# A chain of six 3x3 convolutions: first far slots of x copied on chip, quadrant copies split between ScalarE and GpSimd, rings resized

**Trace summary.** How to read it: one execution, slowest core, us unless ns; L and a number is a source line. 1 busy time by engine, 2 the same in 40 slices (tenths; PEclk the granted TensorE clock), 3 DMA queues, 4 the chain that set the end, 5 groups by cost and what they waited for, 6 DMA issues and landing times.

```text
span 544.6 us, 23807 instructions; the slowest of 8 cores (540.7 to 544.6 us)
## 1 busy us (share of the span) xinstructions
PE 526.0 (97%) x10816; PEld 369.4 (68%) x10816; DVE 289.2 (53%) x332; ACT 299.0 (55%) x356; POOL 393.7 (72%) x356
## 2 busy tenths in 40 slices
PE   7988899999999999999999999999999999999994
PEld 2343368788888677777777777777777776777551
DVE  0164756557455465645546564454656446664322
ACT  1464456664565656556565655656565565557461
POOL 0357698997778788777888877788877777785630
PEclk9998999999999999999999999999999999999998
DMA  7994533322333332233333322333411111111233
GB/s 226 259 255 112 161 104 91 116 79 82 92 108 119 99 126 94 74 87 120 118 101 120 97 79 81 120 119 91 125 64 41 42 62 41 41 60 61 63 98 117
DMA packets 16372, 56.41 MB, mean 104 GB/s; under 512 B 2224, under 2 KB 2992, under 8 KB 16272
## 3 DMA queue, kind: packets, MB, share of 16 engines
q1 hardware_dynamic: 15984, 54.69, 32.7%
q10 hardware_dynamic: 288, 0.20, 0.2%
HBM read 36.73 MB, written 18.16 MB: 101 GB/s over the span
## 4 chain that ended last, share of the span: by engine, by line
PE 84%; ACT 1%; POOL 0%; DVE 0%; issue 0%; DVEq 0%; ACTq 0%; POOLq 0%
PE ps L337 79%; PE ps L274 5%; ACT hidden L418 1%; POOL far L368 0%; ACT near L447 0%; ACT far L454 0%; DVE near L538 0%; DVE far L538 0%; DVEq L113 0%; ACTq L113 0%; POOLq L366 0%; POOLq L363 0%
## 5 line engine op out<-in xcount | busy, mean ns | idle before, releaser
L337 PE MATMUL ps<-near,w 64*32 64x512 f32 (+1 forms) x4864 | 496.9, 545 | 0.0
L337 PE MATMUL ps<-far,w 64*32 64x512 f32 (+1 forms) x4864 | 485.0, 545 | 8.3 <-POOL far L368 6.1
L368 POOL COPY far<-near 32x1028 f32<-32x1028 f32 x310 | 358.0, 1155 | 130.3 <-ACT near L447 53.3
L337 PEld LDWEIGHTS ps<-far,w 64*32 64x32 f32 x4864 | 197.0, 106 | 86.0 <-issue 16.0
L337 PEld LDWEIGHTS ps<-near,w 64*32 64x32 f32 x4864 | 211.6, 106 | 61.5 <-issue 12.6
L538 DVE SCALAR_TENSOR_TENSOR near<-ps,small_sb,far 128x512 f32<-128x512 f32 x128 | 94.4, 792 | 146.0 <-PE ps L337 146.0
L447 ACT ACTIVATE near<-ps,small_sb 128x1024 f32<-128x1024 f32 x64 | 71.3, 1114 | 108.2 <-PE ps L337 108.2
L538 DVE SCALAR_TENSOR_TENSOR far<-ps,final_bias,far 128x512 f32<-128x512 f32 x64 | 48.5, 816 | 74.2 <-PE ps L337 74.2
L418 ACT ACTIVATE hidden<-large_sb,small_sb 128x512 f32<-128x512 f32 (+40 forms) x128 | 74.0, 653 | 2.0 <-PE ps L274 2.0
L454 ACT ACTIVATE far<-ps,small_sb 128x1024 f32<-128x1024 f32 x64 | 70.8, 1107 | 0.0
L439 ACT ACTIVATE near<-near 128x1024 f32<-128x1024 f32 x32 | 33.8, 1058 | 52.2 <-DVE near L514 52.2
(11 more groups left out here) (25 smaller groups left out, 25.1 us busy)
## 6 DMA issues: line engine op xcount, KB each, us to landing
near<-x SPq DMA_DIRECT2D x32, 514.0 KB, 5.4
far<-x SPq DMA_DIRECT2D x32, 514.0 KB, 4.3
out<-far SPq DMA_DIRECT2D x32, 514.0 KB, 5.0
far<-kept SPq DMA_DIRECT2D x10, 128.5 KB, 2.5
w<-weights SPq DMA_DIRECT2D x5, 192.0 KB, 10.2
kept<-near SPq DMA_DIRECT2D x14, 64.2 KB, 3.7
large_sb<-large SPq DMA_DIRECT2D x1, 527.0 KB, 9.4
kept<-near SPq DMA_DIRECT2D x3, 128.5 KB, 2.2
```

The costliest lines, as they stand in the source:

```text
L337: mm = pe.matmul(tile, w_sb[c][half(h), i, t, end, :], src[half(h), f // 2, first:first + count], start=start and L < CONVS, stop=stop)
L368: nc.gpsimd.tensor_copy(out=far(L, k)[q, :, :], in_=near(L, k + 1)[q, :, :]).then_inc(next_in[L][k % FAR[L]], 16)
```

**Starting point.**

- time, median of 3 runs: 546.85 us (546.42 to 548.37)
- profiled execution, span of its slowest core: 544.6 us (cores: 540.7 to 544.6)
- TensorE matmul busy: 526.0 us, 97%
- GpSimd busy: 393.7 us, 72%
- ScalarE busy: 299.0 us, 55%
- VectorE busy: 289.2 us, 53%
- GpSimd's quadrant copies (L368): 310, 1155 ns each
- TensorE in the chain that ended last: 84% of the span

**Task.**

```python
def block(x, w1, b1, w2, b2):                 # for layers 0, 1, 2
    out = relu(conv2d_same(x, w1, b1))        # 3x3, 16 -> 16 channels
    return conv2d_same(out, w2, b2) + x

rel = tril(idx[:, None] - idx[None, :])
pos = maximum(rel.max(-1), abs(L_multiplier * init_L))[:, None]
nd  = log(abs(c * rel) + 1) / (log(abs(c * pos) + 1) + 1e-6)
h   = relu(nd[..., None] * W1[0] + b1)        # 32 hidden values for each pixel
out = x + (einsum('qkm,mh->qkh', h, W2) + b2).transpose(2, 0, 1)
```

**Patch.**

- The far tiles of x for steps 0, 1 and 2 are no longer loaded. VectorE copies two quadrants from the near tile of the same step, GpSimd and ScalarE one quadrant each from the near tile of the next step. The near tiles of steps 0 to 3 are loaded first, and the orders of the other loads shift.
- In the first 18 turns of the order, ScalarE copies one of the two completing quadrants and GpSimd the other; afterwards GpSimd copies both.
- The rings have five slots more in sum: near 4, 3, 2, 3, 3, 4 (were 3, 3, 2, 3, 3, 3) and far 5, 3, 5, 3, 8, 3 (were 5, 3, 6, 2, 5, 3). A smaller scratch for dynamic DMAs is asked for.
- The delays that `order()` assumes are others, and so is the order of the turns.

```diff
--- before.py
+++ after.py
...
@@ -43,16 +24,20 @@
 
 SHARED = (2,)
 
+COPIED = 3
+
+FILLING = 18
+
 TURNED = (0, 0, 1, 1, 0, 0, 1)
-NEAR = (3, 3, 2, 3, 3, 3)
-FAR = (5, 3, 6, 2, 5, 3)
+NEAR = (4, 3, 2, 3, 3, 4)
+FAR = (5, 3, 5, 3, 8, 3)
 SUMS = 3
 PAIR_SUMS = 2
 NEAR_SUMS = {2: 3}
 
 
-LAG = (4.0, 3.5, 4.0, 2.0, 4.0)
-X_LAG = 1.0
+LAG = (3.75, 3.5, 4.0, 3.5, 2.5)
+X_LAG = 1.7
 
 
 def order():
@@ -84,6 +69,8 @@
 
 JOBS = order()
 
+TURN = {job: n for n, job in enumerate(JOBS)}
+
 
 SHARED_TURNS = {job: n for n, job in enumerate(job for job in JOBS if job[0] in SHARED)}
 
@@ -230,11 +217,14 @@
                     sp.dma_start(dst[1, :, 0, :], src[low, 1, :]).then_inc(kept_in[L], 16)
                     sp.dma_start(dst[1, :, 1, :], src[low, 0, :]).then_inc(kept_in[L], 16)
 
-            for k in range(3):
+            for k in range(COPIED + 1):
                 load_near(k)
-                load_far(k)
+            load_far(COPIED)
             load_weights(1)
-            load_far(3)
+            for k in range(COPIED + 1, NEAR[0]):
+                load_near(k)
+            load_far(COPIED + 1)
+            load_weights(2)
             sp.wait_ge(padded, 1)
             for c, k in JOBS:
                 L = c + 1
@@ -242,10 +232,10 @@
                     sp.wait_ge(conv_done[0], k + 1)
                     load_near(k + NEAR[0])
 
-                if c == 0 and k == 0:
-                    load_far(4)
-                elif c == 0 and k < 3:
-                    load_weights(k + 1)
+                if c == 0 and COPIED + 2 + k < FAR[0]:
+                    load_far(COPIED + 2 + k)
+                if c == 1 and k < 1:
+                    load_weights(3)
                 elif c == 1 and k == 1:
                     sp.dma_start(large_sb[:, :], large).then_inc(large_in, 16)
                 elif c == 1 and 2 <= k < 4:
@@ -364,7 +354,7 @@
                 if sums_before is not None:
 
                     pool.wait_ge(*sums_before)
-                for q in (quad(TURNED[L]), quad(2 + TURNED[L])):
+                for q in (quad(TURNED[L]), quad(2 + TURNED[L]))[:1 if TURN[L - 1, k + 1] < FILLING else 2]:
                     nc.gpsimd.tensor_copy(out=far(L, k)[q, :, :], in_=near(L, k + 1)[q, :, :]).then_inc(
                         next_in[L][k % FAR[L]], 16)
 
@@ -376,6 +366,12 @@
                 if k >= PAIR_SUMS:
                     pool.wait_ge(conv_done[L], k - PAIR_SUMS + 1)
                 pair_sums(L, far(L, k), far_sums[L][:, k % PAIR_SUMS, :, :]).then_inc(far_sums_made[L], 1)
+
+            def first_far(k):
+
+                pool.wait_ge(x_near_in[k + 1], 16)
+                q = quad(TURNED[0])
+                nc.gpsimd.tensor_copy(out=far(0, k)[q, :, :], in_=near(0, k + 1)[q, :, :]).then_inc(x_far_in[k], 4)
 
             for L in range(CONVS):
                 at = slice(PLANE, WIDTH, PLANE + 1) if L in SHARED else slice(0, WIDTH, WIDTH - 1)
@@ -385,6 +381,8 @@
             last.then_inc(padded, 1)
             pool.wait_ge(padded, 1)
             quads_before = sums_before = None
+            for k in range(COPIED):
+                first_far(k)
             for c, k in JOBS:
                 L = c + 1
                 if L < CONVS and k > 0:
@@ -454,15 +452,32 @@
                     nc.scalar.activation(far(L, k)[:, :, 1:COLS + 1], sums(j), ACT.Relu,
                                          bias=bias_sb[:, c:c + 1]).then_inc(far_made[L], 1)
 
+            def hand_on(L, k):
+
+                act.wait_ge(far_made[L], k + 1)
+                act.wait_ge(near_made[L], k + 2)
+                q = quad(2 + TURNED[L])
+                nc.scalar.activation(far(L, k)[q, :, :], near(L, k + 1)[q, :, :], ACT.Copy).then_inc(next_in[L][k % FAR[L]], 16)
+
+            def first_far(k):
+
+                act.wait_ge(x_near_in[k + 1], 16)
+                q = quad(2 + TURNED[0])
+                nc.scalar.activation(far(0, k)[q, :, :], near(0, k + 1)[q, :, :], ACT.Copy).then_inc(x_far_in[k], 4)
+
             act.dma_start(w_sb[0][:, 0:3, :, :, :], weights[:, 0]).then_inc(weights_in[0], 16)
             act.dma_start(small_sb[:, :], small).then_inc(small_in, 16)
             act.wait_ge(zeros_made, 1)
             nc.scalar.activation(magnitude[:, 3:4], hidden[:, 0, 0:1], ACT.Ln, bias=1.0)
             act.wait_ge(small_in, 16)
             act.wait_ge(padded, 1)
+            for k in range(COPIED):
+                first_far(k)
             for j, (c, k) in enumerate(JOBS):
                 if c % 2 == 0:
                     relu_level(j, c, k)
+                if c + 1 < CONVS and k > 0 and j < FILLING:
+                    hand_on(c + 1, k - 1)
                 if c == 2 and k == 0:
                     prepare()
                 if c == 4 and k == 0:
@@ -557,10 +572,18 @@
                         nc.vector.tensor_tensor(near_sums[L][:, k % NEAR_SUMS[L], :, :], both[:, :, 0, :],
                                                 both[:, :, 1, :], ALU.add).then_inc(near_sums_made[L], 1)
 
+            def first_far(k):
+
+                dve.wait_ge(x_near_in[k], 16)
+                for q in (quad(1 - TURNED[0]), quad(3 - TURNED[0])):
+                    nc.vector.tensor_copy(out=far(0, k)[q, :, :], in_=near(0, k)[q, :, :]).then_inc(x_far_in[k], 4)
+
             nc.vector.memset(hidden[:, 0, :], 0.0).then_inc(zeros_made, 1)
             dve.wait_ge(small_in, 16)
             nc.vector.tensor_tensor(final_bias[:, :], bias_sb[:, 5:6], out_bias, ALU.add).then_inc(final_bias_made, 1)
             dve.wait_ge(padded, 1)
+            for k in range(COPIED):
+                first_far(k)
             dve.wait_ge(final_bias_made, 1)
             for j, (c, k) in enumerate(JOBS):
                 if c % 2:
@@ -653,7 +676,7 @@
     }
     shared = {name: np.ascontiguousarray(v) for name, v in shared.items()}
     in_maps = [{"x": tiled(a["x"][n]), **shared} for n in range(CORES)]
-    nc = bacc.Bacc("TRN2", target_bir_lowering=False, num_devices=1)
+    nc = bacc.Bacc("TRN2", target_bir_lowering=False, num_devices=1, dynamic_dma_scratch_size=1024)
     aps = {name: nc.dram_tensor(name, v.shape, mybir.dt.from_np(v.dtype), kind="ExternalInput").ap()
            for name, v in in_maps[0].items()}
     out = nc.dram_tensor("out", (STEPS, P, 2, WIDTH), F32, kind="ExternalOutput").ap()
```

**Outcome.** The kernel needs nearly the same time, 0.47% more.

| | before | after |
|---|---|---|
| time, median | 548.15 us (20 runs) | 551.78 us (20 runs) |
| ratio | | 1.0047 [1.0024, 1.0070] |
| profiled execution, its own time | not on record | 551.79 us |
| span of its slowest core | 544.6 us | 549.8 us |

A forecast was written before the change was run, and what follows sets the result against it. The prediction took TensorE as the bound from about 80 us on, with open time in the filling. Its terms, -4 for filling, +1 for the start, -2 for the emptying, sum to -5 us: 541.8 us, range 537.0 to 546.5.

The forecast's parts named there:

- TensorE is never idle after 80 us, and nothing that the change does to the other engines can show there: From about 80 us on: TensorE takes 20.98 matmul records per microsecond without idling, so the change can gain nothing there.
- A hand-over is about 1 us shorter with ScalarE taking a quadrant; -4 us for the filling: Filling of six stages, first 18 turns: each hand-over loses about 1 us; deeper rings and new order help; -4 us.
- the whole 4.6 us of missing records: Between 40 and 80 us: 742 matmul records against 839 at full rate, some 4.6 us lost, mostly to late far tiles.
- The first turn starts 1.7 us later, +1 us net: Start: first turn waits for VectorE's two copies, begins near 12.1 us, +1.7 us; fewer loads leave +1 us net.
- More far slots leave filler for the emptying, -2 us: End of the kernel: more far slots let early stages leave filler for the emptying; -2 us, the least certain term.
- The rival named in the prediction: Whole kernel: late first turn, new holes in the order, ScalarE's waits delaying its relus; about 549 us, no separate chance given.

The follow-up runs named there:

- the first four experiments: Changed kernel with near load moved (543.42 us), with old order (547.31 us); kernel before with new order (546.06 us); changed kernel, convolution 2 without sums (551.08 us).

**Why the prediction was wrong.**

Three terms are used below. A turn is one step of one of the six convolutions on TensorE; there are 192, numbered from 0. Time lost by a turn is its start less the undisturbed lengths of the turns before it, as a median of the eight cores unless a core is named. TensorE is n instructions beyond when it has issued n more than 256 for each 16 KB packet of its program that has landed.

**The main cause.** The changed kernel is slower because TensorE pauses in the middle of the kernel, with every operand there, in and behind the turns of convolution 2. The new order of turns issues the 514 KB store of a finished tile and the 514 KB load of x's next near tile within 0.9 us of each other, some 4 us ahead of convolution 2's turn. That turn needs 74 instructions per microsecond where the others need 37. In the profiled execution six of eight cores lost 6.2 to 8.8 us in this way between turns 30 and 140. With that load alone moved behind convolution 2's turn, every core lost 0.3 us there and the kernel took 543.42 us, a ratio of 0.9955 [0.9935, 0.9974] to before, in place of 1.0047 [1.0024, 1.0070]. So the bunched transfers are a cause without which the loss is gone.

What they hold up is, for about half of the loss, TensorE's program: some 22 of the 45 us that the six cores lost together lie in turns whose longest gap stands at the point where TensorE was 443 instructions beyond and went on only behind the next packet. Its packets started up to 12.0 us apart on these cores, at most 9.5 us apart before. For the other half the supply of instructions is argued: with convolution 2 computed in full-width products, at 37 instructions per microsecond, nothing was lost on any core of the one execution, although the store and the load stayed bunched; but its data packets were slow on three cores only, and less so than in the changed kernel.

**"TensorE is never idle after 80 us, and nothing that the change does to the other engines can show there": this step failed.** It held for the operands. But the order of turns also sets when loads and stores are issued, and I had given the new order a value for the filling and the emptying only. In the kernel before, TensorE was already up to 371 instructions beyond; at 443 it stands still, and the busy rows do not show that margin. The step is wrong by +6.9 us in the profiled execution, which is more than the whole forecast gain. It is not the whole miss: with the load moved and this loss gone, the kernel was 0.45% faster than before, half of what was forecast, and the rest lies in the start and the emptying.

**"A hand-over is about 1 us shorter with ScalarE taking a quadrant; -4 us for the filling": the mechanism was right, and the stretch lost 4.4 us less; but not all of that is the split's.** Between turns 4 and 30 the median core lost 7.0 us in place of 11.4. TensorE's waits for a completed far tile fell from 6.1 to 7.4 us a core to 1.8 to 2.6 us; with the split undone they were 5.7 to 6.0 us on the six cores whose granted clock was 0.986 or more, and these lost 23.4 to 28.6 us by turn 30, in place of 22.5. These are TensorE's lines of the slowest core, before and after (total us, times, longest):

```profile
PE ps L337 <- POOL far L368: 6.1, 5, 2.1
```

```profile
PE ps L327 <- POOL far L358: 2.4, 2, 1.7
PE ps L327 <- ACT far L460: 0.2, 1, 0.2
```

Two other things are in the 4.4 us. The clock: the row of 40 to 60 us shows 0.91 before and 1.00 after. On six of the eight cores before, it fell to half for a while between 33 and 50 us, and they lost 11.4 to 13.3 us in this stretch, the other two about 10 and 11; after the change it fell there on none. The forecast put the whole 4.6 us of missing records down to late far tiles. And the late start: with the far tiles of x loaded again the same stretch lost 9.4 us and not 7.0. Start and filling together gained 0.7 us by turn 30 (23.2 to 22.5), where -3 was forecast; with the far tiles loaded again it was 2.4 us.

**"The first turn starts 1.7 us later, +1 us net": the right sign, mis-sized.** It cost 5.5 us, of which turns 1 to 3 gave back 1.8, so +3.7 net; against the kernel with the far tiles loaded again 1.7 us of it were left by turn 30. The far half of the first turn began at 8.2 to 10.4 us before (median 9.1) and at 12.1 to 13.8 us after (median 13.3). The forecast took its start from the 10.38 us of one core, the latest of the eight. The timelines of core 6 of the changed kernel, VectorE, TensorE and then GpSimd, with the view of VectorE's six copies (ns, shortest, median and longest):

```profile
9.83 1.01 DVE L583 TENSOR_TENSOR final_bias<-small_sb 128x1 f32<-128x1 f32 x1 [8.43 <-DMA small_sb<-small]
10.88 5.75 DVE L579 COPY far<-near 32x1028 f32<-32x1028 f32 x6
...
12.34 0.63 PE L327 MATMUL ps<-far,w 64*32 64x512 f32 x4 [3.88 <-DVE far L579]
...
9.80 1.03 POOL L374 COPY far<-near 32x1028 f32<-32x1028 f32 x1 [8.54 <-DMA near<-x]
```

```profile
L579 DVE COPY far<-near x6: 685/693/1419, 10.9 to 15.9; 32x1028 f32<-32x1028 f32 x6
```

Over all cores such a copy took 0.69 us, as forecast, or 1.41 to 1.52 us when GpSimd was copying beside it for 0.86 us or more. On core 6 the two that the first turn needs were quick, and 12.34 us is near the forecast's 12.1. On five other cores the second took 1.42 to 1.52 us, and the first turn's far half began at 13.0 to 13.8 us.

What I left out besides is the clock. After these 3.88 us of waiting the windows show TensorE's granted clock at 0.50, that is 1.2 GHz, from 13.5 to 16.5 us, where it stayed at 1.00 in the kernel before, whose wait there was 1.47 us:

```profile
12.00:13.50 1.50, 1.16 (x24) 0.50 (x32) 1.47 (x2) 1.19 (x2) 1.15 (x2) 0.95 0.97 307
13.50:16.50 3.00, 3.00 (x33) 0.83 (x25) 2.91 (x4) 0.92 (x1) 1.13 (x1) 0.50 0.65 197
```

By the Trainium skill, "TensorE: Matmul & The Clock Gate", Part 1, the clock falls to half when the engine has idled and comes back with sustained work; the trace agrees on seven of eight cores, while core 4, after 3.50 us of waiting, stayed at 1.00. From the far half of the first turn to the next turn the median core took 3.7 us in place of 2.2. With the far tiles loaded again, and all else as in the change, 9.0 us were lost before turn 1 in place of 14.2.

**"More far slots leave filler for the emptying, -2 us": right in sign, half the size.** The last 51 turns lost 3.7 us in place of 4.6, that is -0.9 us.

**The rival named in the prediction** (a late start, holes in the new order, ScalarE held up by its new waits, 549 us) gave a time on the right side of before, but not the reason. The start was late, by more than it said, and yet the kernel with the load moved has the same start and is faster than before. TensorE's waits for ScalarE's copies of quadrants came to between nothing and 1.5 us a core (0.2 us on the slowest).

**What stays open.** Bunched transfers ahead of convolution 2 are needed for the large loss, but not enough. The new order and rings alone, in the kernel before (x's near ring kept at three slots), took 546.06 us (1.0002 [0.9987, 1.0018]) and lost at most 2.1 us on a core between turns 30 and 140; the change without the on-chip copies lost at most 3.3 us, without the split at most 2.6 us. Only all parts together lost 6 to 9 us, in the one profile that there is of them. What stopped TensorE at about 370 us on all six cores, at only some 300 instructions beyond, is open too. The two cores of a pair (0 and 1, 2 and 3, ...) go together: over 19 executions of the changed kernel their spans correlate at 0.90, and 49 of 152 core spans exceed 546 us; before, over 23 executions beside the first four experiments, the correlation is 0.25 and no core exceeds 546 us. The Trainium skill, "HBM Reference", section "Specifications (TRN2)", says that the two cores of a pair share one HBM domain and its bandwidth; the pairwise loss agrees with that. Whether the pair's cores run closer in phase once their start waits for copies and not for loads was not seen, as the traces of two cores have no common zero.

**What to carry to other kernels.**

A TensorE stream with no idle time can still be near a limit that the busy rows don't show: count instructions per microsecond in each stage, and compare TensorE's position with the instruction packets landed. When an order of work is changed, list also what it does to the transfers: whether large loads and stores now start together, and which stage comes right after them; a load with 24 turns of slack can be issued anywhere. And price a longer wait at the start with the half clock that can follow it, from the cores' median and not from one core.

**What the runs showed of the hardware that I had not expected.**

- TensorE stood for 1 to 2 us inside a turn that has no wait, with its releaser shown as "issue". In 12 of the 23 gaps over 0.6 us it had then issued 443 instructions more than 256 times the packets landed, on all six slow cores, and in 11 of these it went on 1.3 to 1.5 us after a packet had landed. The same place of a block shows in gaps of four of the six other kernels measured.
- Packets of the program took about the same time themselves in every kernel (1.04 to 1.22 us in the mean, 200 to 400 us); it was their coming that was late: on core 0, 12.0 us lay between two starts (373.9 and 385.9 us) ahead of the gap at 387 us, where TensorE uses up a block in 6 us on average.
- A VectorE copy of 32 partitions by 1,028 elements took 0.69 us, about the 0.70 us of one of 128 partitions by 1,026, but 1.41 to 1.52 us when GpSimd was copying a quadrant for 0.86 us or more of it; GpSimd's copies took 1.03 to 1.51 us there. VectorE's addition of 128 x 1, 0.16 us before, took 0.37 to 1.01 us beside the copies of GpSimd and ScalarE.
